# Value product by seven products per 256 tokens, with its weight planes made in the last key step

## Chip, cores and metric

The kernel runs on all 8 cores of one Trainium2 chip. Each core computes one of the 8 sequences of the batch alone; no data passes between cores. The time is the device time of the slowest core in microseconds (us).

## Reference

Input x is (8, 4096, 1024) in float32. Cut to what matters here:

```python
# layer part 1 (RWKV block), per sequence of 4096 tokens, D = 1024, F = 4096
xn  = layer_norm(x);  k, v, r = mixed(xn) @ w_key, @ w_value, @ w_recept
x1  = x + (wkv(w, u, k, v) * sigmoid(r)) @ w_output
xn2 = layer_norm(x1)
fk  = mixed(xn2) @ f_w_key            # (4096, 4096)
fr  = mixed(xn2) @ f_w_recept         # (4096, 1024)
vk  = square(relu(fk)) @ f_w_value    # the value product: (4096, 4096) @ (4096, 1024)
y1  = layernorm(x + x1 + sigmoid(fr) * vk)
# layer part 2 (gated feed-forward, int weights / 127, hidden 3072)
h   = silu(y1 @ wg.T) * (y1 @ wu.T)
out = layernorm(y1 + h @ wd.T)
```

## The kernel before

The instruction streams are written by hand, one function per engine and stage; counting semaphores carry every dependence, and each engine takes its list strictly in order. The stages follow one another:

- A (`a_*`): key, value and receptance of the attention part, 8 steps of 512 tokens. The wkv scan (`w_*`) runs along in units.
- C (`c_*`): 16 steps of 256 tokens: output product, second layer norm, the key product `f_w_key` in 8 groups of 512 columns (L899), relu and square, receptance (L916). Squared keys go to memory as `fk2_d`, sigmoids as `sfr_tm`, x1 as `x1_tm`. In `ACT_SQ` groups ScalarE squares, in the others VectorE (`c_relu2`, L974).
- P (`p_*`), the value stage: 32 steps of 128 tokens. Each step is two products (output columns 0 to 511 and 512 to 1023) of 32 matmuls 128x512, stationary the squared keys of 128 tokens, moving the value weights `fwv_sb`, which lie in SBUF as bfloat16 (8 loads by GpSimd's queue, `fwv_load`). The first two steps are interleaved by weight chunk (L1230), the rest is L1241. VectorE adds x and x1 (L1251), multiplies the product by the sigmoid on the way out of PSUM (L1257), adds (L1260), takes statistics (L1274 to L1277), GpSimd the inverse root (L1280, L1282), VectorE applies it (L1263). ScalarE makes the bfloat16 copy with signs (`p_yb`) and stores y1. SP loads keys (`p_fk_load`, 1 MB each, four buffers), x1, x and the sigmoids, and in step 11 issues the 16 transposes of `g_yt_load(0)`.
- G and D (`g_*`, `d_*`), four groups of 1024 tokens: gate and up products (L1531), then the down product in four units of 256 tokens (L1594, the first of them also L1621). Both stages already use the scheme of seven products for a 2x2 block of operands: sums of the operand quarters are formed first ("planes", "token planes"), seven products are accumulated, and the quarters of the result are put together while PSUM is emptied (`d_add`, L1809). The token planes of a group are made by VectorE in `g_plane` (L1441, L1443, L1446, L1449) from the transposed y1, which ScalarE's queue fetches by 16 transposing DMAs (L1432) when a group's gate product is done.

In unit v of a down stage VectorE's list before the change contains

```python
                d_r7(e, i, v)
                d_c4(e, i, v)
                if more:
                    g_plane(e, i + 1, v - 1)
                d_r4(e, i, v - 1)
                d_stats(e, k - 1)
                d_r6(e, i, v)
```

so plane sum 0 stands in the second unit (v = 1), sums 1 and 2 in the third and fourth, and sum 3 behind r5 of the fourth. `r1` to `r7` are the evictions, each of which lets a later product reuse a bank; `c1` to `c4` are the operand sums.

## Time and profile before

| what | value |
|---|---|
| median of 3 runs | 2567.43 us (2566.65 to 2906.6) |
| the profiled execution, device time | 2588.75 us |
| its span, slowest core (core 2) | 2587.2 us |
| spans of the 8 cores | 2532.7 to 2587.2 us |
| TensorE busy | 2436.3 us, 94% |
| VectorE busy | 1708.3 us, 66% |
| ScalarE busy | 1027.4 us, 40% |
| GpSimd busy | 472.6 us, 18% |
| mean granted clock, core 2 | 0.971 |

The profiler records one execution, on the slowest of its cores. Busy shares are means over stages with different limits. Matmuls are pipelined: one lasts 379 ns in the records although the next starts earlier, so their rate is read from the starts. A hole is idle time between two merged rows of the timeline; the bracket tells what ended it. A granted clock of 1.00 is TensorE's full speed.

### The profile page before, as it was taken

The numbers are of one execution on the slowest core, as the hardware profiler recorded it, in microseconds if no ns is written. First come the engines' busy times: TensorE is split into PE (matmuls) and PEld (weight loads), VectorE is DVE, ScalarE is ACT, GpSimd is POOL, SyncE is SP. The second block draws the span as 40 slices with busy tenths as digits, with TensorE's granted clock in tenths as the row PEclk, the third lists the DMA queues.
The fourth block names the chain that finished last, engine by engine and source line by source line (L and its number), as shares of the span: only waits on it lengthen the run. The fifth ranks groups of instructions, "written<-read, shape, count | busy, mean of one in ns | idle before, by whom it ended". The sixth has DMA issues, their size and how long they took to land.

```text
span 2587.2 us, 42570 instructions; the slowest of 8 cores (2532.7 to 2587.2 us)
## 1 busy us (share of the span) xinstructions
PE 2436.3 (94%) x13248; PEld 1313.7 (51%) x13248; DVE 1708.3 (66%) x2406; ACT 1027.4 (40%) x1554; POOL 472.6 (18%) x809
## 2 busy tenths in 40 slices
PE   5999999689999999999999999999899989989997
PEld 2444444466767767676444444444344434434443
DVE  5778786478787887632444544588677677767775
ACT  5556653356667666553000100255034204402420
POOL 2121221111111111010000000144023203312320
PEclk8889999899999999999999999999999999999999
DMA  9569879865655656477778778397635725553532
GB/s 203 183 187 244 232 221 216 204 192 189 199 196 186 204 186 205 163 166 193 229 232 239 241 239 267 110 152 128 133 82 87 138 86 90 85 144 82 90 74 90
DMA packets 284333, 439.04 MB, mean 170 GB/s; under 512 B 49104, under 2 KB 153552, under 8 KB 284112
## 3 DMA queue, kind: packets, MB, share of 16 engines
q1 hardware_dynamic: 180976, 248.59, 30.7%
q0 software_dynamic: 36416, 83.89, 20.7%
q10 hardware_dynamic: 66720, 103.83, 11.7%
q8 instruction: 111, 1.82, 0.3%
q14 instruction: 110, 0.90, 0.1%
HBM read 352.37 MB, written 159.38 MB: 198 GB/s over the span
## 4 chain that ended last, share of the span: by engine, by line
PE 64%; DVE 11%; DMA 9%; issue 6%; ACTq 3%; ACT 3%; SPq 2%; DVEq 1%; POOL 0%; POOLq 0%
PE psum L1531 22%; PE psum L1241 14%; PE psum L487 9%; PE psum L1594 8%; PE psum L899 6%; DMA arena<-x 4%; ACTq L1432 3%; DMA arena<-w_d 3%; DVE arena L259 2%; DVE arena L265 2%; DVE arena L974 2%; DMA w_d<-arena 1%; DVE arena L990 1%; PE psum L938 1%; DVE arena L982 1%
## 5 line engine op out<-in xcount | busy, mean ns | idle before, releaser
L1531 PE MATMUL psum<-arena 128*128 128x512 bf16 x2688 | 582.7, 379 | 3.7 <-ACT arena L1716 2.3
L899 PE MATMUL psum<-arena 128*128 128x256 bf16 x4096 | 463.0, 273 | 36.7 <-DVE arena L974 36.6
L899 PEld LDWEIGHTS psum<-arena 128*128 128x128 bf16 x4096 | 399.9, 98 | 91.3 <-issue 41.6
L1531 PEld LDWEIGHTS psum<-arena 128*128 128x128 bf16 x2688 | 262.6, 98 | 322.1 <-issue 7.6
L1241 PE MATMUL psum<-arena 128*128 128x512 bf16 x1920 | 416.4, 380 | 2.8 <-DVE arena L1257 2.8
L487 PE MATMUL psum<-arena 128*128 128x512 bf16 x1536 | 375.5, 404 | 20.5 <-ACT arena L659 7.4
L1594 PE MATMUL psum<-arena 128*128 128x512 bf16 x1296 | 290.1, 386 | 30.7 <-DVE arena L1809 27.3
L1241 PEld LDWEIGHTS psum<-arena 128*128 128x128 bf16 x1920 | 188.2, 98 | 230.9 <-issue 5.5
L487 PEld LDWEIGHTS psum<-arena 128*128 128x128 bf16 x1536 | 156.9, 103 | 214.0 <-issue 111.2
L1594 PEld LDWEIGHTS psum<-arena 128*128 128x128 bf16 x1296 | 127.3, 99 | 192.8 <-issue 47.9
L1716 ACT ACTIVATE arena<-psum 128x512 f32<-128x512 f32 x96 | 57.3, 597 | 402.4 <-PE psum L1531 401.8
L1088 ACT ACTIVATE arena<-psum 128x1024 f32<-128x1024 f32 x128 | 130.3, 1018 | 145.5 <-PE psum L899 145.5
L259 DVE TENSOR_TENSOR_SCAN arena<-arena 128x513 f32<-128x513 f32 x128 | 149.8, 1213 | 53.8 <-DMA arena<-w_d 47.1
L1294 ACT ACTIVATE arena<-arena 128x512 bf16<-128x512 f32 x32 | 20.2, 630 | 391.6 <-DVE arena L1263 391.1
L974 DVE SCALAR_TENSOR_TENSOR arena<-psum,arena 128x1024 bf16<-128x1024 f32 x80 | 97.7, 1222 | 105.1 <-ACT arena L1088 104.0
L1280 POOL TENSOR_SCALAR arena<-arena 128x1 f32<-128x1 f32 x66 | 14.9, 225 | 763.5 <-DVE arena L1277 762.2
L1251 DVE SCALAR_TENSOR_TENSOR arena<-arena 128x1024 f32<-128x1024 f32 x32 | 39.2, 1225 | 172.2 <-DMA arena<-x 172.2
L938 PE MATMUL psum<-arena 128*128 128x512 bf16 x512 | 119.5, 393 | 18.2 <-DMA arena<-y_d 7.1
L505 DVE SCALAR_TENSOR_TENSOR arena<-arena 128x512 bf16<-128x512 f32 x192 | 130.1, 746 | 0.6
L1809 DVE SCALAR_TENSOR_TENSOR arena<-psum,arena 128x512 f32<-128x512 f32 x112 | 77.4, 691 | 66.0 <-PE psum L1594 62.3
L1786 DVE SCALAR_TENSOR_TENSOR arena<-psum,arena 128x512 f32<-128x512 f32 x96 | 66.3, 691 | 78.3 <-PE psum L1531 78.3
L916 PE MATMUL psum<-arena 128*128 128x512 bf16 x512 | 113.1, 379 | 0.0
(127 smaller groups left out, 2878.3 us busy)
## 6 DMA issues: line engine op xcount, KB each, us to landing
w_d<-arena SPq DMA_DIRECT2D x96, 512.0 KB, 5.3
arena<-w_d SPq DMA_DIRECT2D x64, 768.0 KB, 6.2
arena<-x SPq DMA_DIRECT2D x68, 512.0 KB, 7.8
fk_d<-arena ACTq DMA_DIRECT2D x128, 256.0 KB, 3.1
arena<-fk_d SPq DMA_DIRECT2D x32, 1024.0 KB, 8.9
arena<-wg POOLq DMA_DIRECT2D x48, 512.0 KB, 5.3
arena<-wu POOLq DMA_DIRECT2D x48, 512.0 KB, 5.3
x_tm<-arena ACTq DMA_DIRECT2D x32, 512.0 KB, 3.2
```

The costliest lines, as they stand in the source:

```text
L259: e.tensor_tensor_scan(AB[:, a, 0:513], dw[:, b:b + 1].to_broadcast([128, 513]), w[:, a, 7:520], 0.0, ALU.mult, ALU.add).then_inc(W_sc, 1)
L487: ins = e.matmul(bank[n % 6], w_sb[p][oc // 4][:, kc, oc % 4 * 128:oc % 4 * 128 + 128], mx[p][:, kc, :], start=(kc == 0), stop=(kc == DC - 1))
L505: e.scalar_tensor_tensor(mx[p][:, dc, :], dn[:, dc, :], P["tm" + p][:, dc:dc + 1], xn[:, dc, 0:512], ALU.mult, ALU.add).then_inc(done, 1)
L899: ins = e.matmul(fkb[2 * (g % 2) + j // 2][:, :, j % 2, :], fwk_sb[g][:, kc, j * 128:j * 128 + 128], mk2[i % 2][:, kc, :], start=(kc == 0) ...
L916: ins = e.matmul(bank[6 - 2 * q + oh], mr2[i % 2][:, kc, q * 128:q * 128 + 128], fwr_sb[:, kc, oh * 512:oh * 512 + 512], start=(kc == 0), ...
L938: ins = e.matmul(out_bank(i, q, oh), yc2[i % 2][:, kc, q * 128:q * 128 + 128], wo_sb[:, kc, oh * 512:oh * 512 + 512], start=(kc == 0), sto ...
L974: e.scalar_tensor_tensor(fst[n % 4], ps[:, b:b + 2, :].rearrange("p b x -> p (b x)"), 0.0, rt2[n % 2], ALU.max, ALU.mult).then_inc(C_sv, 1)
L1088: e.activation(rt2[n % 2], ps[:, b:b + 2, :].rearrange("p b x -> p (b x)"), AF.Relu).then_inc(C_re, 1)
L1241: ins = e.matmul(bank[2 * s + oh], fkq[q % 4][:, fc, :], fwv_sb[:, fc, oh * 512:oh * 512 + 512], start=(fc == 0), stop=(fc == FC - 1))
L1432: e.dma_start(yp[:, j, :], yb_d[r, 128 * dc:128 * dc + 128], transpose=True).then_inc(G_yt, 16)
L1531: ins = e.matmul(out, w[:, 128 * c:128 * c + 128], yp[:, yj + c, :], start=(first and c == 0), stop=(c == 3), skip_group_check=True)
L1594: ins = e.matmul(out, left[:, c, :], wd_plane(right, c)[:, 0, :], start=(first and c == 0), stop=(c == NH - 1), skip_group_check=True)
```

## The change

The value stage is rebuilt on the scheme of seven products. A unit is 256 tokens (two halves of 128) by 4096 keys (two halves of 16 chunks) by 1024 outputs (two halves of 512). `p_product` is 16 matmuls 128x512, and a unit has seven of them. Four key blocks A11, A22, A21, A12 of 512 KB are loaded per unit into six block buffers. VectorE forms c1 to c4 from them. ScalarE copies products 2, 7 and 5 out of PSUM (`p_copy`), VectorE adds 6, 1 and 3 to these copies and multiplies product 4 by the sigmoid (`p_r4`). The sigmoid product of the other three quarters and the sum x + x1 go to GpSimd (`p_mult`, `p_sum`). The weight planes (16 of 20 plane sums) are made by VectorE between the squares of the last key step, the other four at the start of the value stage. The transposes of `g_yt_load(0)` are issued two at a time at the ends of units 5 to 12; the token planes of the first group are made in the last value unit, and the first gate product stands between the last two value products. In the down stages plane sum 0 goes to the third unit, behind c1 of the fourth, and sums 1, 2 and 3 go to the fourth. Several buffers change place. The waits at the head of `g_vector` are gone.

```diff
-            if i == NC - 1:
-                p_fk_load(e, 0)
-                p_fk_load(e, 1)
+            if i == NC - 1:
+                for j in (0, 2, 1, 3):
+                    p_fk_load(e, 0, j)
+                p_fk_load(e, 1, 0)
...
     def fwv_load(e, j):
-        n = FC // 8
-        e.dma_start(fwv_sb[:, n * j:n * j + n, :], fwv_h.rearrange("(c p) o -> p c o", p=128)[
-            :, n * j:n * j + n, :]).then_inc(P_w[j], 16)
+        w, (kh, oh) = wraw[j // 2], ((0, 0), (0, 1), (1, 1), (1, 0))[j // 2]
+        c = 16 * kh + 8 * (j % 2)
+        e.dma_start(w[:, 8 * (j % 2):8 * (j % 2) + 8, :],
+                    fwv_h.rearrange("(c p) o -> p c o", p=128)[:, c:c + 8, 512 * oh:512 * oh + 512]
+                    ).then_inc(P_w[j // 2], 16)
...
+    def c_last_vector(e):
+        i = NC - 1
+        c_relu2(e, i, 0)
+        p_plane(e, 0)
+        p_plane(e, 1)
+        c_relu2(e, i, 2)
+        for n in range(2, 6):
+            p_plane(e, n)
+        c_relu2(e, i, 4)
+        p_plane(e, 6)
+        p_plane(e, 7)
+        c_relu2(e, i, 5)
+        p_plane(e, 8)
+        p_plane(e, 9)
+        c_relu2(e, i, 6)
+        for n in range(10, 16):
+            p_plane(e, n)
...
+    def p_fk_load(e, v, j):
+        m = 4 * v + j
...
+        elif j == A11:
+            e.wait_ge(P_pm, pcount(v - 2, 6))
+            e.wait_ge(P_sp, 4 * (v - 2) + 3)
+        elif j == A22:
+            e.wait_ge(P_pm, pcount(v - 2, 4))
+            e.wait_ge(P_sp, 4 * (v - 2) + 4)
+        elif j == A21:
+            e.wait_ge(P_pm, pcount(v - 1, 2))
+            e.wait_ge(P_sp, 4 * (v - 1) + 3)
+        else:
+            e.wait_ge(P_pm, pcount(v - 1, 7))
+            e.wait_ge(P_sp, 4 * (v - 1) + 2)
...
     def p_sync(e):
...
+        p_fk_load(e, 1, A22)
+        for v in range(NV):
+            more = v + 1 < NV
+            if v >= 1 and more:
+                p_fk_load(e, v + 1, A11)
+            if more:
+                p_fk_load(e, v + 1, A21)
+            p_x_load(e, 2 * v)
+            if more:
+                p_fk_load(e, v + 1, A12)
+            if v >= 1 and more:
+                p_fk_load(e, v + 1, A22)
+            p_x_load(e, 2 * v + 1)
+            if 5 <= v < 13:
...
+                for dc in (2 * (v % 4), 2 * (v % 4) + 1):
+                    g_yt_load(e, 0, (v - 5) // 4, dc)
...
+    def p_gpsimd(e):
+        p_sum(e, 0)
+        p_sum(e, 1)
+        for v in range(1, NV):
+            p_mult(e, 2 * v - 2)
+            if v >= 2:
+                p_sum(e, 2 * v - 1)
+            p_mult(e, 2 * v - 1)
...
+            p_rstd(e, 2 * v - 2)
...
+            p_rstd(e, 2 * v - 1)
+            p_sum(e, 2 * v)
...
     def p_tensor(e):
...
+        p_p2(e, 0)
+        p_p7(e, 0)
+        p_p6(e, 0)
+        p_p5(e, 0)
+        p_p1(e, 0)
+        for v in range(1, NV):
+            p_p2(e, v)
+            p_p3(e, v - 1)
+            p_p7(e, v)
+            p_p4(e, v - 1)
+            p_p6(e, v)
+            p_p5(e, v)
+            p_p1(e, v)
+        p_p3(e, NV - 1)
+        g_p6(e, 0)
+        p_p4(e, NV - 1)
...
+    def p_c2(e, v):
...
+        e.scalar_tensor_tensor(fk(v, A21), fk(v, A21), -1.0, fk(v, A22), ALU.mult, ALU.subtract
+                               ).then_inc(P_sp, 1)
...
+    def p_c4(e, v):
...
+        e.scalar_tensor_tensor(pc4, pc3, -1.0, fk(v, A12), ALU.mult, ALU.subtract
+                               ).then_inc(P_sp, 1)
...
     def p_vector(e):
...
+        for v in range(1, NV):
+            last = v == NV - 1
+            p_c1(e, v)
+            p_c2(e, v)
+            p_r3(e, v - 1)
+            p_c3(e, v)
+            p_residual(e, 2 * v - 2)
+            p_stats(e, 2 * v - 2)
+            if last:
+                e.wait_ge(P_pm, pcount(v, 2))
+                g_plane(e, 0, 0)
+            p_r4(e, v - 1)
+            p_apply(e, 2 * v - 2)
+            p_residual(e, 2 * v - 1)
+            p_r6(e, v)
+            p_stats(e, 2 * v - 1)
+            if last:
+                g_plane(e, 0, 1)
+            p_c4(e, v)
+            p_apply(e, 2 * v - 1)
+            p_r1(e, v)
+        g_plane(e, 0, 2)
+        p_r3(e, NV - 1)
+        g_plane(e, 0, 3)
+        g_combine(e, 0)
+        p_r4(e, NV - 1)
+        p_residual(e, NQ - 2)
+        p_stats(e, NQ - 2)
+        p_residual(e, NQ - 1)
+        p_stats(e, NQ - 1)
+        p_apply(e, NQ - 2)
+        p_apply(e, NQ - 1)
...
     def d_vector(e, i):
...
                 d_c2(e, i, v)
+                if v == 3 and more:
+                    g_plane(e, i + 1, 1)
                 d_r3(e, i, v - 1)
...
                 d_c4(e, i, v)
-                if more:
-                    g_plane(e, i + 1, v - 1)
+                if v == 3 and more:
+                    g_plane(e, i + 1, 2)
                 d_r4(e, i, v - 1)
...
                 d_c1(e, i, v + 1)
+                if v == 2 and more:
+                    g_plane(e, i + 1, 0)
```

## Rows read from the trace of the kernel before

**Rows 1.** The page's busy time (share of the span) and instructions of each engine.

```profile
PE 2436.3 (94%) x13248; PEld 1313.7 (51%) x13248; DVE 1708.3 (66%) x2406; ACT 1027.4 (40%) x1554; POOL 472.6 (18%) x809
```

**Rows 2.** Timeline of TensorE, value stage: start, us, line, count, [idle before <-releaser].

```profile
1212.23 27.79 PE L1230 MATMUL psum<-arena 128*128 128x512 bf16 x128
...
1239.86 165.92 PE L1241 MATMUL psum<-arena 128*128 128x512 bf16 x768
...
1408.58 250.49 PE L1241 MATMUL psum<-arena 128*128 128x512 bf16 x1152 [2.80 <-DVE arena L1257]
...
1658.90 8.17 PE L1531 MATMUL psum<-arena 128*128 128x512 bf16 x36
...
1668.30 5.64 PE L1531 MATMUL psum<-arena 128*128 128x512 bf16 x24 [1.23 <-DVE arena L1780]
...
1676.24 131.51 PE L1531 MATMUL psum<-arena 128*128 128x512 bf16 x608 [2.30 <-ACT arena L1716]
```

**Rows 3.** The same timeline in the four down stages.

```profile
1847.93 41.35 PE L1594 MATMUL psum<-arena 128*128 128x512 bf16 x180 [9.14 <-DVE arena L1809]
...
2076.03 41.65 PE L1594 MATMUL psum<-arena 128*128 128x512 bf16 x180 [5.67 <-DVE arena L1809]
...
2305.55 41.24 PE L1594 MATMUL psum<-arena 128*128 128x512 bf16 x180 [6.44 <-DVE arena L1809]
...
2504.37 62.32 PE L1594 MATMUL psum<-arena 128*128 128x512 bf16 x288
```

**Rows 4.** Table by stretches: busy (count) per engine, granted clock, DMA share, GB/s.

```profile
1212.00:1659.00 447.00, 444.20 (x2051) 200.93 (x2050) 196.26 (x257) 35.06 (x61) 28.39 (x66) 1.00 0.76 231
...
1240.00:1330.00 90.00, 90.00 (x419) 40.79 (x417) 44.69 (x61) 8.04 (x14) 6.28 (x16) 1.00 0.84 259
...
1844.00:1889.00 45.00, 41.07 (x180) 18.17 (x180) 33.69 (x49) 0.00 (x0) 3.88 (x10) 0.90 0.25 94
```

**Rows 5.** Timeline: the transposes issued by SP and ScalarE, and VectorE's wait.

```profile
1369.61 24.48 SPq L1432 DMA_TRANSPOSE arena<-yb_d  x16
...
1812.88 28.99 ACTq L1432 DMA_TRANSPOSE arena<-yb_d  x16
...
1843.43 1.23 DVE L1441 TENSOR_TENSOR arena<-arena 128x2048 bf16<-128x2048 bf16 x1 [10.74 <-DMA arena<-yb_d]
```

**Rows 6.** Groups of VectorE: line, forms, count, busy us, mean ns, idle before.

```profile
L1257 DVE SCALAR_TENSOR_TENSOR arena<-psum,arena 128x512 f32<-128x512 f32 x64 | 42.2, 688 | 36.9 <-PE psum L1241 18.7 <-PE psum L1230 12.9 <-DVE arena L1251 5.4
...
L1260 DVE SCALAR_TENSOR_TENSOR arena<-arena 128x1024 f32<-128x1024 f32 x32 | 39.2, 1225 | 3.3
...
L1263 DVE TENSOR_SCALAR arena<-arena 128x1024 f32<-128x1024 f32 x32 | 26.0, 813 | 40.5 <-POOL arena L1282 40.5
...
L1274 DVE BATCH_NORM_STATS2 arena<-arena 128x6 f32<-128x512 f32 x64 | 44.4, 694 | 10.1 <-DVE arena L1809 6.8
...
L1277 DVE BATCH_NORM_AGGREGATE arena<-arena 128x2 f32<-128x12 f32 x64 | 13.4, 209 | 7.0 <-DVE arena L1275 0.5
```

**Rows 7.** Timeline: VectorE and GpSimd at the same time, two places.

```profile
610.84 1.28 DVE L265 SCALAR_TENSOR_TENSOR arena<-arena 128x1024 f32<-128x1024 f32 x1
...
611.21 1.06 POOL L242 TENSOR_SCALAR arena<-arena 128x2 f32<-128x2 f32 x1 [0.25 <-POOL arena L248]
...
1675.02 1.15 POOL L1526 TENSOR_TENSOR arena<-arena 128x512 bf16<-128x512 f32 x1 [0.57 <-DVE arena L1786]
...
1675.06 1.66 DVE L1417 TENSOR_TENSOR arena<-arena 128x1024 bf16<-128x1024 bf16 x1
```

**Rows 8.** Timeline of the last key step: last weight quarter's issue, key matmuls.

```profile
1167.70 1.49 POOL L872 DMA_DIRECT2D arena<-fwv  x2 [15.23 <-PE psum L954]
...
1177.38 28.11 PE L899 MATMUL psum<-arena 128*128 128x256 bf16 x256
```

**Rows 9.** Landing of the eight weight loads, line L872.

```profile
DMA to landing us min/median/max: 11.2/16.8/25.8
```

**Rows 10.** Landing of the 32 key loads of 1 MB, line L1178.

```profile
DMA to landing us min/median/max: 6.6/8.9/19.1
```

More of the change, by code:

```diff
@@ L994, in c_vector @@
         c_first_vector(e)
-        for i in range(1, NC):
-            v, more, w = c_unit(i), i < NC - 1, c_units(i) > 0
+        for i in range(1, NC - 1):
+            v, more, w = c_unit(i), True, c_units(i) > 0
             w4 = c_units(i) == 4
@@ L1451, in g_sync @@
     def g_sync(e):
-        e.wait_ge(P_mm, 2 * NQ)
-        for s in range(2):
-            e.wait_ge(P_to[s], 16 * (NQ // 2))
+        for s in range(4):
+            e.wait_ge(P_to[s], 16 * (NQ // 4))
         for i in range(NG):
@@ L1657, in g_tensor @@
     def g_tensor(e):
-        g_p6(e, 0)
         for i in range(NG):
```

470 lines of the change are left out of this document (316 added, 154 removed).

## The prediction, made before the change was run

> **What bounds the kernel now.** I read, in this order: the page's busy shares and its chain by line; TensorE's timeline over the value stage and over the four down stages; the table by stretches for clock and DMA; the transposes and who waits for them; last the durations of single operations. TensorE is busy for 94% of the span [rows 1], and the chain by line is mostly its matmuls: time comes from fewer matmuls or from fewer holes between them.
>
> The value stage (L1230, L1241) runs from 1212.23 to 1659.07 us, 446.8 us for 2048 matmuls [rows 2]. Its first 128 start 27.63 us ahead of the next group, so one 128x512 matmul takes 0.2158 us at full clock; 2048 are 442.0 us. The other 4.8 are one hole: 2.80 us for VectorE's eviction, and a second part in which 1152 matmuls last 250.5 instead of 249.0, with a short slow-clock piece around it. That hole comes from the 16 transposes that SP issues in one block of 24.5 us [rows 5], behind which the residual loads stand.
>
> The down stages have a hole that is no work at all. In three of the four, TensorE stops in the second unit for 9.14, 5.67 and 6.44 us, and the 180 matmuls after it last 41.35, 41.65 and 41.24 us [rows 3], where 180 x 0.2158 is 38.85; the granted clock in that stretch is 0.90 [rows 4], so part of them ran at the lower of its two levels. The fourth stage, which has no next group to fetch, runs its 288 matmuls in 62.32 without a hole [rows 3]. The reader is to see the cause in rows 5: ScalarE's queue issues 16 transposes over 29 us from 1812.88, and VectorE waits 10.74 us for the last in the plane sum L1441, which is queued ahead of the evictions that TensorE needs.
>
> **The change, part by part.** The sum is made against the profiled execution, 2588.75 us (span 2587.2), which is 21.3 over the median of 2567.43; I carry the difference over to the median.
>
> (a) Fewer matmuls. Per 256 tokens 7 products of 16 replace 128 matmuls of the same shape: 112, and over 16 units 1792 instead of 2048. 256 x 0.2158 = -55.2 us, all of it on the path, as TensorE was hardly idle here. The new unit is 112 x 0.2158 = 24.2 us.
>
> (b) Transposes. SP now issues them two at a time at the ends of units 5 to 12; at 24.48/16 = 1.5 us each [rows 5] that is 3 us of a 24.2 us unit in which SP has some ten other issues. The hole of (the 4.8 us above) goes: -4.8 in this execution; cores 0 and 6, which I looked at too, show hardly any hole there, so I count -2 for the median.
>
> (c) VectorE's new unit. Four evictions at 0.69, two residuals at 1.23, two statistics at 0.69+0.68+0.21, two applies at 0.81 [rows 6]: 10.0 us. Two bf16 sums of 2048 elements at 1.22 (the plane sum of rows 5 has that form). The two others (second and fourth key sum) are scalar_tensor_tensor on bf16, of which the trace has none: 1.22 is the lower end; the upper is 2.29, by the step from 512 elements (0.69) to 1024 (1.23). I take 2.29, since every scalar_tensor_tensor here costs the same whatever its output type. Sum 17.0 of 24.2 us. GpSimd gets a product of 1024 and one of 512 elements and two sums of 1024; at 1.15 us per 512 [rows 7] that is 8.1, with the two small root steps some 9.7. These two engines exclude each other: a sum of VectorE that usually takes 0.69 lasts 1.66 when a GpSimd operation is under way, and a GpSimd step of 0.3 lasted 1.06, to the end of VectorE's scalar_tensor_tensor with two operands in SBUF [rows 7]. So of VectorE's operations only evictions and statistics (5.9 us) run beside GpSimd: VectorE needs at most 17.0 + 9.7 - 5.9 = 20.8, under 24.2. The Trainium skill (SBUF — State Buffer, section "SBUF: two separate sides") has the same as an exclusive lock of the whole instruction, for perf-mode and two-input operations alike; it speaks against giving GpSimd products here, and by it the bound is the 20.8 above, and no more.
>
> I laid the operations of one unit out in time (0 = end of the last product before it). p3 needs the eviction of p1 and has p2 (3.45 us) between; p4 needs r3 and has p7 between; p1 needs r6 and has p5 between. Each eviction is 0.69 plus some 0.15 of latency, so each has 2.6 us to spare. With locks counted, c1 ends at 3.1, c2 at 7.7, c3 at 11.2, r6 at 18.1 (wanted by 20.7), c4 at 22.1, the last apply at 23.7, just ahead of r1 at 24.3. I put +1 for stray waits; 0 to 5.
>
> (d) Key blocks. Four loads of 0.5 MB in place of two of 1 MB, six buffers. The tight one is A21: its buffer is free at the end of c3 (11.2) and c1 of the next unit wants it at about 25.5, so it has 14 us; a load of twice the size lands in 6.6 to 19.1, median 8.9 [rows 10]. Traffic: the stage moves the same bytes, 231 GB/s over 447 us, in some 390: 265 GB/s; one stretch of 90 us already ran at 259 with a DMA share of 0.84 and a full clock [rows 4]. Nothing to add. The Trainium skill (DMA: Bandwidth & Descriptors, section "Bandwidth") wants transfers of at least 1 MiB; halving them speaks against this change. Here the kernel's own 512 KB loads are the ones that share those 259 GB/s, so I give it weight only as a rival.
>
> (e) The last key step. Sixteen plane sums of 1.22 (19.5 us) join five squares of 1.23 on VectorE, inside 28.1 us of key matmuls and 7 us of receptance [rows 8]. A square stands at most one pair of planes behind (2.4 us), group g+2 wants it about 2.4 us later; the last six planes run beside the receptance product and end near 1212, where p7 wants them at 1215.5. The fourth weight quarter is issued at 1167.7 and lands by 1167.7+25.8 = 1194 [rows 8, 9]; it is wanted at 1201. Its rows are half as long as before, so it may be later: 0 to +5, I take +1. The fifth plane set (4.9 us) stands ahead of p1, which has p6 and p5 in front: hidden.
>
> (f) From value to gate. In the last unit p3 follows p1 at once and waits for r1 (0.85, or 2.5 with the three extra plane sums and the lock); then the first gate product wants all four token planes, the last of which runs behind r3: another 2. Behind the last eviction VectorE owes two residuals, two statistics and two applies, 8.6 us with the root step, where before it owed one set (the hole pair of 1.23 and 2.30, in all 17.3 us for 60 matmuls that need 12.9: 4.4 lost [rows 2]). Laid out, the gate's second p1 waits 3.3, its p4 1.9, and 2.5 behind ScalarE's copies: 7.7 + 4.6 - 4.4 = +8. Bounds +3 (short bf16 form) and +13.
>
> (g) Down stages. The first plane sum moves from unit 2 to unit 3, behind the first key sum of unit 4: 10.5 products of 2.6 us past the 1843.4 at which the last transpose had landed [rows 5], less the 9.1 of the hole, so at about 1861, with 18 us of room. The three stretches give back 9.14+5.67+6.44 = 21.25, and 2.5+2.8+2.4 = 7.7 of slow clock: -28.9. Unit 4 gets three sums (3.7 us) in place of two; VectorE has there about 13.3+3.7+1.8 = 18.8 beside 84 x 0.2158 = 18.1 of matmuls, so up to 0.7 each: +1 in all, 0 to +4. Next late after the hole is the reload of an output tile behind its store, which has 3 us and more.
>
> Sum: -55.2 - 4.8 + 1 + 1 + 8 - 28.9 + 1 = -78, which makes 2511 for this execution. For the median, with -2 for (b): -75, **2492 us**, 2.9% faster. A measurement of this kernel tells about 2% from no change.
>
> **The rivals.** *R1: VectorE and GpSimd become the bound.* For: the lock, VectorE full from 11 to 24 us in my layout, waits for root steps in it. Against: 20.8 of 24.2. If dependences stretch the unit to 26.5: 15 x 2.3 = +35, 2527. Chance 0.14.
>
> *R2: the hole in the down stages only shrinks.* The transposes or the output reloads end later than 1843 + 18 now that nothing waits for them. For: every later load of that stage was so far covered by the hole. Against: 18 us of room, and a fourth stage without transposes that has no hole. Half the 28.9 stays: 2507; all of it: 2521. Chance 0.08.
>
> *R3, slower: the six-buffer loop.* c3 frees the A21 buffer, SP (in order, behind the x loads) reloads it, c1 and c2 and c3 of the next unit need it. The loop is the landing plus some 10.3 us; it takes over from the matmuls when landings pass 14, and cancels the whole gain when they pass 19 (15 units x 5). At 21 us the unit is 31.3: 2492 + 107 = 2599. For: one landing of 19.1 [rows 10] and the halved transfers. Against: median 8.9 for twice the bytes. Chance 0.04.
>
> **How the numbers follow.** Forecast 0.72, its own range 2478 to 2509 (from +3 and the lower ends, to +13 with +5 and +5). R1 0.14, R2 0.08, R3 0.04, and 0.02 that the seven products bring no shorter stage at all. For eight in ten the range takes in the middle of R1: 2478 to 2528. Over 2% faster is below 2516: the forecast, a fifth of R1, over half of R2: 0.79. Within 2%: 0.16. Slower: 0.05.
>
> **What the profile after would show.** Value stage: 1792 matmuls in about 388 us, no hole over 1 us between its second and fifteenth unit; if VectorE precedes most holes and its busy share nears 0.9, R1 holds; if c1 waits for a key load, R3. bf16 scalar_tensor_tensor at 2.3 us. At the gate's start holes of some 12 us in all. In every down stage 288 matmuls in 62 to 64 us at clock 1.00, and no wait of L1441's successor for the transposes. What would prove me wrong: a steady hole once per unit.

## The result, and the profile after

The changed kernel takes 2492.97 us (median of 4 runs, 2491.53 to 2494.02) against 2567.38 for the kernel before on the same chip: a ratio of 0.9711, 95% interval 0.9692 to 0.973. The forecast was 2492. Its total came out within 1 us, but by luck: the stages below give some 6 us less than the sum had, and some 6 us from outside them make up for it. The profiled execution took 2493.6 us, span 2492.1 on core 6, cores 2469.3 to 2492.1. Executions in which one die ran at a lower clock are left out of the ratios and, but for the kernel before, of the medians of the table below.

The busy time of the page answers to [rows 1]: 256 matmuls fewer, VectorE at 75% where it had 66%, GpSimd at 26% where it had 18%.

```profile
PE 2353.6 (94%) x12992; PEld 1282.4 (51%) x12992; DVE 1861.6 (75%) x2458; ACT 1053.5 (42%) x1602; POOL 658.8 (26%) x873
```

TensorE's timeline over the value stage (L1330) and the start of the gate stage (L1836) answers to [rows 2]: start, us, line, count, idle time before and what ended it.

```profile
1188.09 141.87 PE L1330 MATMUL psum<-arena 128*128 128x512 bf16 x656
1330.22 51.96 PE L1330 MATMUL psum<-arena 128*128 128x512 bf16 x240 [0.27 <-DVE arena L1488]
1382.50 34.93 PE L1330 MATMUL psum<-arena 128*128 128x512 bf16 x160 [0.32 <-DMA arena<-fk_d]
1418.83 152.11 PE L1330 MATMUL psum<-arena 128*128 128x512 bf16 x704 [1.39 <-ACT arena L1602]
1575.39 6.36 PE L1330 MATMUL psum<-arena 128*128 128x512 bf16 x16 [4.46 <-DVE arena L1488]
1584.01 1.51 PE L1836 MATMUL psum<-arena 128*128 128x512 bf16 x4 [2.25 <-DVE arena L1755]
1585.31 4.86 PE L1330 MATMUL psum<-arena 128*128 128x512 bf16 x16
1590.01 6.21 PE L1836 MATMUL psum<-arena 128*128 128x512 bf16 x28
1599.99 1.02 PE L1836 MATMUL psum<-arena 128*128 128x512 bf16 x4 [3.78 <-DVE arena L1731]
1602.59 139.50 PE L1836 MATMUL psum<-arena 128*128 128x512 bf16 x632 [1.57 <-DVE arena L2092]
```

The first four rows are the steady units: 1760 matmuls from 1188.09 to 1570.93 us, 382.8 us where 1760 x 0.2158 is 379.8. Three small holes, 1.98 us, are all there is in fifteen units of this core. On the other cores the same stretch takes from 380.0 (core 7, no hole) to 386.1 us (core 5, 4.72 us of holes), 382.9 on the mean. Then come four holes, 12.1 us, around the last unit. From 1570.93 to 1742.09 there are 700 matmuls, which need 151.1 us and here take 171.2: 20.1 lost, of which the holes are 12.1 and the rest is slow clock behind them.

The stretches of 288 matmuls in the four down stages, which answer to [rows 3], have no hole left:

```profile
1749.57 62.32 PE L1902 MATMUL psum<-arena 128*128 128x512 bf16 x288
...
1969.48 62.32 PE L1902 MATMUL psum<-arena 128*128 128x512 bf16 x288
...
2189.39 62.32 PE L1902 MATMUL psum<-arena 128*128 128x512 bf16 x288
...
2409.31 62.32 PE L1902 MATMUL psum<-arena 128*128 128x512 bf16 x288
```

The table by stretches (columns as in [rows 4]) shows the clock. The value stage moves 257 GB/s at a full clock; the 31 us behind the last steady unit run at a granted 0.83; a down stage has 1.00 where a stretch of it had 0.90.

```profile
1188.00:1571.00 383.00, 380.88 (x1762) 171.69 (x1759) 316.31 (x280) 60.72 (x107) 197.99 (x124) 1.00 0.95 257
1571.00:1602.00 31.00, 19.59 (x68) 7.54 (x68) 21.23 (x25) 3.61 (x7) 12.03 (x9) 0.83 0.47 154
...
1749.00:1812.00 63.00, 62.89 (x292) 28.30 (x290) 47.22 (x68) 0.00 (x0) 5.45 (x12) 1.00 0.49 134
```

VectorE's groups from 1213 to 1550 us, thirteen to fourteen units (columns as in [rows 6]), and below them the landing of the key loads, line L1246, which answers to [rows 10]:

```profile
L1519 DVE TENSOR_SCALAR arena<-arena 128x1024 f32<-128x1024 f32 x28 | 44.1, 1575 | 22.5 <-POOL arena L1575 22.5
L1456 DVE SCALAR_TENSOR_TENSOR arena<-arena 128x2048 bf16<-128x2048 bf16 x13 | 43.9, 3378 | 13.2 <-DMA arena<-fk_d 12.6
L1508 DVE SCALAR_TENSOR_TENSOR arena<-arena 128x1024 f32<-128x1024 f32 x28 | 41.6, 1485 | 2.2 <-POOL arena L1320 2.2
L1475 DVE SCALAR_TENSOR_TENSOR arena<-arena 128x2048 bf16<-128x2048 bf16 x14 | 32.1, 2292 | 0.4
L1466 DVE TENSOR_TENSOR arena<-arena 128x2048 bf16<-128x2048 bf16 x14 | 28.3, 2021 | 0.0
```

```profile
DMA to landing us min/median/max: 4.0/10.3/16.6
```

L1475, the fourth key sum, always takes 2.29 us. That is the value taken for scalar_tensor_tensor on bfloat16, of which the trace before had none. L1456 is the same instruction on other buffers and has a mean of 3.38, L1466 has 2.02 where its form takes 1.22, the apply L1519 1.58 where [rows 6] has 0.81. What stretches them is GpSimd, as the experiments below show for the apply and for short sums.

In the last key step of this core the planes ran as laid out. VectorE ends the fourth quarter of them at 1187.4, and TensorE goes from the receptance (L919) into the value stage with no hole. On three other cores it does not go so well: TensorE waits for the squares (L977) or ScalarE (L1117), 3.09 us on core 5, 1.60 on core 2, 1.60 in two holes on core 4. From the start of the last 256 key matmuls to the first value product the eight cores take 35.9 us on the mean, 34.9 in the kernel before, where no core has a hole there.

```profile
1181.18 7.07 PE L919 MATMUL psum<-arena 128*128 128x512 bf16 x32
...
1182.80 4.63 DVE L1434 TENSOR_TENSOR arena<-arena 128x2048 bf16<-128x2048 bf16 x4
```

Since a total is set by whichever core is late in that execution, the comparisons below use means over the eight cores of one profiled execution each, for three stretches: first value product to first gate product, that to the first down product, and from there to the start of the last down matmul. The matmuls alone would need 532.3 us for the first two together in the changed kernel (2460 x 0.2158, and the hole of 1.43 at the first down product) and 587.5 before.

| kernel | median us | ratio to before (95%) | value to gate | gate to down | sum | down |
|---|---|---|---|---|---|---|
| before | 2567.38 | | 444.3 | 151.0 | 595.3 | 763.6 |
| changed | 2492.97 | 0.9711 (0.9692 to 0.973) | 394.4 | 160.3 | 554.7 | 735.4 |
| down_sums_back | 2521.08 | 0.9831 (0.98 to 0.9862) | 394.3 | 158.9 | 553.2 | 766.8 |
| down_sums_only | 2534.45 | 0.9884 (0.9865 to 0.9903) | 443.9 | 150.7 | 594.6 | 736.1 |
| last_unit_order | 2490.2 | 0.9705 (0.9679 to 0.9731) | 386.2 | 163.3 | 549.5 | 735.3 |
| last_unit_and_tail | 2485.8 | 0.9702 (0.968 to 0.9724) | 385.8 | 164.1 | 549.9 | 735.2 |
| short_key_sums | 2484.23 | | 388.4 | 159.2 | 547.6 | 735.4 |
| a21_late | 2617.13 | | 504.7 | 158.3 | 663.0 | 735.4 |
| transposes_at_once | 2505.52 | | 408.6 | 159.0 | 567.6 | 735.2 |
| last_tiles_on_vector | 2493.26 | | 387.1 | 166.4 | 553.5 | 735.2 |
| sums_on_vector | 2484.14 | 0.9716 (0.966 to 0.9772) | 390.1 | 161.1 | 551.2 | 736.1 |
| signs_in_evictions | 2481.28 (of two) | 0.9686 (0.962 to 0.9752) | 389.6 | 159.7 | 549.3 | 735.5 |
| signs_and_order | 2481.28 | 0.9711 (0.9638 to 0.9783) | 386.4 | 164.0 | 550.4 | 735.2 |
| signs_and_sums | 2489.55 | 0.97 (0.9682 to 0.9717) | 388.5 | 161.7 | 550.2 | 735.9 |

The medians come from several series, each with its own runs of the kernel before: the kernel before took 2565.02 beside the first four experiments, 2563.91 beside the next four, 2556.78 beside the next three and 2566.09 beside the last, so medians of different series differ by some 10 us for the same kernel. How far the stage sums can be trusted shows where the code is the same: 554.7 and 553.2, 595.3 and 594.6; from gate to down 160.3, 158.9, 158.3 and 159.0 in four kernels with the same code there. A difference of 1.5 us in a sum, or of 2 in one stretch, says nothing.

### The profile page after: what moved, and what is told of

It is laid out like the page before. It is cut to its first block, busy times and chain, and to the rows that moved or that the text cites. A ratio compares the mean times of both kernels' runs of the same rounds, so it can differ in the third digit from the quotient of the medians.

```text
span 2492.1 us, 42982 instructions; the slowest of 8 cores (2469.3 to 2492.1 us)
## 1 busy us (share of the span) xinstructions
PE 2353.6 (94%) x12992; PEld 1282.4 (51%) x12992; DVE 1861.6 (75%) x2458; ACT 1053.5 (42%) x1602; POOL 658.8 (26%) x873
## 4 chain that ended last, share of the span: by engine, by line
PE 63%; DVE 13%; DMA 11%; issue 6%; ACT 3%; SPq 1%; POOL 1%; DVEq 1%; ACTq 1%; POOLq 0%
PE psum L1836 23%; PE psum L1902 11%; PE psum L1330 9%; PE psum L486 8%; PE psum L902 7%; DMA arena<-x 4%; DMA arena<-w_d 3%; DVE arena L258 2%; DMA arena<-fk_d 2%; DVE arena L264 2%; DVE arena L977 2%; DVE arena L993 1%; DMA w_d<-arena 1%; PE psum L941 1%; DVE arena L985 1%
## 5 line engine op out<-in xcount | busy, mean ns | idle before, releaser
L1836 PE MATMUL psum<-arena 128*128 128x512 bf16 x2688 | 585.8, 380 | 7.6 <-DVE arena L1731 3.8
L902 PEld LDWEIGHTS psum<-arena 128*128 128x128 bf16 x4096 | 401.0, 98 | 89.3 <-issue 38.1
L1836 PEld LDWEIGHTS psum<-arena 128*128 128x128 bf16 x2688 | 263.3, 98 | 327.9 <-issue 15.1
L1330 PE MATMUL psum<-arena 128*128 128x512 bf16 x1792 | 392.0, 382 | 6.5 <-DVE arena L1488 4.7
L486 PE MATMUL psum<-arena 128*128 128x512 bf16 x1536 | 350.8, 385 | 20.7 <-ACT arena L658 15.1
L1902 PE MATMUL psum<-arena 128*128 128x512 bf16 x1296 | 282.3, 379 | 9.1 <-DVE arena L2121 5.7
L1330 PEld LDWEIGHTS psum<-arena 128*128 128x128 bf16 x1792 | 175.9, 98 | 222.7 <-issue 15.6
L486 PEld LDWEIGHTS psum<-arena 128*128 128x128 bf16 x1536 | 151.5, 99 | 196.7 <-issue 35.8
L1902 PEld LDWEIGHTS psum<-arena 128*128 128x128 bf16 x1296 | 126.0, 98 | 164.7 <-issue 14.6
L2023 ACT ACTIVATE arena<-psum 128x512 f32<-128x512 f32 x96 | 57.3, 597 | 360.1 <-PE psum L1836 359.5
L258 DVE TENSOR_TENSOR_SCAN arena<-arena 128x513 f32<-128x513 f32 x128 | 149.9, 1213 | 56.5 <-DMA arena<-w_d 50.0
L977 DVE SCALAR_TENSOR_TENSOR arena<-psum,arena 128x1024 bf16<-128x1024 f32 x80 | 97.7, 1222 | 92.5 <-ACT arena L1111 92.2
L1573 POOL TENSOR_SCALAR arena<-arena 128x1 f32<-128x1 f32 x66 | 45.1, 684 | 375.3 <-DVE arena L1570 373.3
L941 PE MATMUL psum<-arena 128*128 128x512 bf16 x512 | 118.5, 391 | 21.9 <-DMA arena<-y_d 12.8
L1602 ACT ACTIVATE arena<-psum 128x512 f32<-128x512 f32 x48 | 27.3, 596 | 206.0 <-DMA y_tm<-arena 131.7
L919 PE MATMUL psum<-arena 128*128 128x512 bf16 x512 | 113.1, 379 | 0.0
L1312 POOL TENSOR_TENSOR arena<-arena 128x1024 f32<-128x1024 f32 x32 | 79.0, 2469 | 119.9 <-DMA arena<-sfr_tm 119.9
## 6 DMA issues: line engine op xcount, KB each, us to landing
arena<-fk_d SPq DMA_DIRECT2D x64, 512.0 KB, 10.3
```

The costliest lines, as they stand in the source:

```text
L258: e.tensor_tensor_scan(AB[:, a, 0:513], dw[:, b:b + 1].to_broadcast([128, 513]), w[:, a, 7:520], 0.0, ALU.mult, ALU.add).then_inc(W_sc, 1)
L486: ins = e.matmul(bank[n % 6], w_sb[p][oc // 4][:, kc, oc % 4 * 128:oc % 4 * 128 + 128], mx[p][:, kc, :], start=(kc == 0), stop=(kc == DC - 1))
L902: ins = e.matmul(fkb[2 * (g % 2) + j // 2][:, :, j % 2, :], fwk_sb[g][:, kc, j * 128:j * 128 + 128], mk2[i % 2][:, kc, :], start=(kc == 0) ...
L919: ins = e.matmul(bank[6 - 2 * q + oh], mr2[i % 2][:, kc, q * 128:q * 128 + 128], fwr_sb[:, kc, oh * 512:oh * 512 + 512], start=(kc == 0), ...
L941: ins = e.matmul(out_bank(i, q, oh), yc2[i % 2][:, kc, q * 128:q * 128 + 128], wo_sb[:, kc, oh * 512:oh * 512 + 512], start=(kc == 0), sto ...
L977: e.scalar_tensor_tensor(fst[n % 4], ps[:, b:b + 2, :].rearrange("p b x -> p (b x)"), 0.0, rt2[n % 2], ALU.max, ALU.mult).then_inc(C_sv, 1)
```

## Experiments

Each starts from the changed kernel unless it says otherwise.

**The two parts apart.** down_sums_back puts the plane sums of the down stages back where they stood; down_sums_only is the kernel before with only these moved.

```diff
-                if v == 3 and more:
-                    g_plane(e, i + 1, 1)
                 d_r3(e, i, v - 1)
...
-                if v == 3 and more:
-                    g_plane(e, i + 1, 2)
+                if more:
+                    g_plane(e, i + 1, v - 1)
                 d_r4(e, i, v - 1)
...
                 d_c1(e, i, v + 1)
-                if v == 2 and more:
-                    g_plane(e, i + 1, 0)
```

> The changed kernel with the token-plane sums of the down stages at their old places (sum 0 in the second unit). Theory: the wait for the transposes is all of the down stages' share. From the first to the last down product the eight cores took 763.6 us on average before and 735.3 after, so putting the sums back costs 28, and gives about 2521 us (2515 to 2527), with three holes of 5 to 10 us on TensorE in the second units. Rival: the holes belonged to the old value stage's buffers or to queued stores, and do not come back: under 2500.

> The kernel before with only the sums of the down stages moved, the value stage left as it was. Theory: the two parts add up, so 2567 - 28 = 2539 us (2535 to 2544); each down stretch of 288 matmuls lasts 62.3 us. Rival: the moved sums need the change's buffer layout or its shorter queues: 2550 or more.

Measured: 28 us slower than the changed kernel (31 by the ratios), and 31 us faster than the kernel before. TensorE's timeline of down_sums_back (core 2) has the old hole again, in the same place; in the third group it is 10.96 us:

```profile
1776.06 41.41 PE L1902 MATMUL psum<-arena 128*128 128x512 bf16 x176 [4.90 <-DVE arena L2121]
...
2007.12 41.92 PE L1902 MATMUL psum<-arena 128*128 128x512 bf16 x176 [8.59 <-DVE arena L2121]
```

By stage the move is worth 31.4 us one way (766.8 to 735.4) and 27.5 the other (763.6 to 736.1); the value stage doesn't notice it. The parts add up, and R2 is out.

**The order of the last unit.** In the last unit the fourth key sum and the eviction r1, for which TensorE waits, are moved ahead of the statistics and the apply of the tile before.

```diff
             p_r6(e, v)
+            if last:
+                p_c4(e, v)
+                g_plane(e, 0, 1)
+                p_r1(e, v)
+                g_plane(e, 0, 2)
+                g_plane(e, 0, 3)
+                p_stats(e, 2 * v - 1)
+                p_r3(e, v)
+                p_apply(e, 2 * v - 1)
+                continue
...
```

> In the last value unit VectorE takes c4, plane 1, r1, planes 2 and 3, statistics, r3, apply, in place of statistics, plane 1, c4, apply, r1, plane 2, r3, plane 3. Theory: between value and gate some 19.7 us are lost where 4.3 were before, because r1 and plane 3 come late on VectorE (holes of 4.46 and 2.25) and because the matmuls behind a hole run at the lower clock (some 4.7). With r1 at its earliest the first hole is about 1, the second about 0: 2493 - 9 = 2484 us. Rival: what is lost is set by VectorE's total work up to the first gate products, so the hole only moves behind the last eviction: -3 or less, 2490 or more.

Measured: 8.2 us shorter up to the first gate product, 3.0 longer behind it. TensorE's timeline (core 4; the first row is p3 behind r1):

```profile
1566.33 3.61 PE L1330 MATMUL psum<-arena 128*128 128x512 bf16 x15 [1.13 <-DVE arena L1488]
...
1577.24 1.02 PE L1841 MATMUL psum<-arena 128*128 128x512 bf16 x4 [1.70 <-ACT arena L2028]
1580.83 6.73 PE L1841 MATMUL psum<-arena 128*128 128x512 bf16 x19 [2.57 <-DVE arena L1739]
1590.24 1.02 PE L1841 MATMUL psum<-arena 128*128 128x512 bf16 x4 [2.68 <-DVE arena L1736]
```

The hole of 4.46 is 1.12 or 1.13 on all eight cores, and its 16 matmuls run at full pace (3.61 us for 6.36). So the wait for r1 was one of order: r1 stood behind an apply. A part comes back as 1.70, 2.57 and 2.68 behind the last unit, since VectorE owes the work that was postponed. The net is 5.2 us (554.7 to 549.5), between the 9 of the theory and the 3 of the rival; in the ratio (0.9705 to 0.9711) it does not show.

> The order of the last unit as in the run before this one, and behind it the residual and statistics of the first of the last two tiles and the second gate combine moved ahead of the last eviction. Theory: four operations less (5 us) stand between the last eviction and what the gate product waits for, so the hole of 3.78 falls to about 1: 2479 us. Rival: the gate's start is held by ScalarE's copies, so no gain over the run before (2484).

last_unit_and_tail goes on in the same way behind the last unit: the residual and statistics of the first of the last two tiles and the second combine of gate weights ahead of r4, and the last statistics behind an apply.

```diff
         g_combine(e, 0)
-        p_r4(e, NV - 1)
         p_residual(e, NQ - 2)
         p_stats(e, NQ - 2)
+        g_combine(e, 1)
+        p_r4(e, NV - 1)
         p_residual(e, NQ - 1)
+        p_apply(e, NQ - 2)
         p_stats(e, NQ - 1)
-        p_apply(e, NQ - 2)
```

It gives 549.9 against 549.5: nothing, which is its rival's number. In VectorE's timeline the three combine sums, moved forward, take 2.34, 2.83 and 1.45 us beside GpSimd and later, alone, 0.40, 0.68 and 0.69. That this is where the gain went is not shown; the next run asks.

**Is it the lock?** last_tiles_on_vector starts from last_unit_and_tail and takes GpSimd's last two sigmoid products and its last sum over to VectorE.

> The kernel last_unit_and_tail (2485.8) with the products of the last two tiles and the last residual sum on VectorE in place of GpSimd. Theory: in the transition VectorE's short instructions are stretched by GpSimd's that run at the same time (the combines took 2.34, 2.83 and 1.45 us where 0.42 to 0.69 is their own time), so that without them the holes of 2.54 and 3.42 us shrink: 2481 (2478 to 2484), stretch from first value to first down product 545. Rival: it is VectorE's own queue that is late, and the products add some 3 us to it: 2486 to 2490.

VectorE's timelines of the two kernels, first last_unit_and_tail, then last_tiles_on_vector:

```profile
1575.85 2.34 DVE L1737 TENSOR_TENSOR arena<-arena 128x512 bf16<-128x512 bf16 x1
1578.12 2.83 DVE L1738 TENSOR_TENSOR arena<-arena 128x1024 bf16<-128x1024 bf16 x1
```

```profile
1579.68 0.69 DVE L1317 TENSOR_TENSOR arena<-arena 128x512 f32<-128x512 f32 x1 [7.37 <-DMA arena<-sfr_tm]
...
1582.15 0.42 DVE L1738 TENSOR_TENSOR arena<-arena 128x512 bf16<-128x512 bf16 x1
```

Both theories missed what decided. With GpSimd silent the same sum takes 0.42 instead of 2.34, so the lock is what stretched it. But the last product needs sigmoids that land only at 1579.6, and the wait for them, which in the changed kernel is GpSimd's (5.38 us there), now stands at the head of VectorE's queue for 7.37 us: 553.5, 3.6 longer than without the step. The edit moved a wait together with the work.

**The price of the two key sums.** short_key_sums writes c2 and c4 as plain additions. It leaves out their signs, so its value product is not the reference's.

```diff
-        e.scalar_tensor_tensor(fk(v, A21), fk(v, A21), -1.0, fk(v, A22), ALU.mult, ALU.subtract
-                               ).then_inc(P_sp, 1)
+        e.tensor_tensor(fk(v, A21), fk(v, A21), fk(v, A22), ALU.add).then_inc(P_sp, 1)
```

> Each of the two key sums of a unit written as scalar_tensor_tensor (2.29 us for 128x2048 bf16 in the changed kernel) becomes a plain addition (1.22 us for the like third sum), so VectorE has 2.1 us less to do in each of the 15 units. The signs of these two sums are left out, so that the value product is not the reference's. Theory: the form's price lies in slack (VectorE's own work is 17.0 of 24.2 us), and only the last unit shows some of it, so 2490 (2486 to 2494), with the stretch from the first value product to the first down product 2 to 4 us shorter. Rival: VectorE or the port it shares with GpSimd bounds the unit; then 15 units give back a good part of 15 x 2.1 us: 2470 or less.

TensorE's timeline (core 4; a few of the 1776 records are missing from it):

```profile
1188.86 380.03 PE L1330 MATMUL psum<-arena 128*128 128x512 bf16 x1725
1570.73 3.61 PE L1330 MATMUL psum<-arena 128*128 128x512 bf16 x15 [1.84 <-DVE arena L1486]
```

On that core the fifteen steady units have no hole at all, and r1's is 1.84. The mean gain of 7.1 us is more than the 2 to 4 expected, and far from the 15 x 2.1 = 32 by which VectorE's work shrank. Only 2.8 us of it come from the steady units (382.9 to 380.1 on the mean of the cores); 3.2 come from the last unit, and the 1.1 behind the gate is within the spread. VectorE is not the bound of a steady unit: its slack swallows nine tenths of the 32 us.

**The lock in steady units.** sums_on_vector takes the sums x + x1 out of GpSimd's list and gives them to VectorE (2.4 us more per unit).

```diff
     def p_residual(e, k):
+        p_sum(e, k)
```

> All the residual sums (x plus x1, two of 128x1024 f32 per unit) on VectorE in place of GpSimd. GpSimd has then some 4.7 us less per unit, VectorE 2 x 1.2 us more, and what is left for the lock between them is only the products and root steps. Theory: the steady unit is bound by TensorE and VectorE has spare in it (17.0 us of its own work of 24.3, now 19.4), so the sum of the two effects is small: first value product to first gate product 394 (391 to 399), total 2493 (2488 to 2500). Rival R1 with VectorE's own work as the bound: the unit stretches by 0.5 us or more, 15 x 0.5 = +8 or more: 2501 or more. Rival R1 with the lock as the bound: the stretch shrinks to 388 or less, 2487 or less.

Measured: 390.1 to the first gate product, under the 391 at which the theory's range began and over the 388 of the lock's rival. The median of 2484.14 is in that rival's range, but the kernel before is 10.6 us faster in this series too, and the ratio (0.9716) is that of the changed kernel. Timeline of core 4, TensorE, then one apply of VectorE:

```profile
1179.84 380.03 PE L1324 MATMUL psum<-arena 128*128 128x512 bf16 x1760
1562.91 5.30 PE L1324 MATMUL psum<-arena 128*128 128x512 bf16 x16 [3.04 <-DVE arena L1482]
...
1588.95 1.86 PE L1831 MATMUL psum<-arena 128*128 128x512 bf16 x4 [6.37 <-DVE arena L1726]
```

```profile
1561.24 0.81 DVE L1514 TENSOR_SCALAR arena<-arena 128x1024 f32<-128x1024 f32 x1 [0.54 <-POOL arena L1570]
```

The steady units are without a hole on all eight cores although VectorE has more to do, and the apply takes 0.81 us, the mean of 28 of them too, where it took 1.58. The lock is not gone: the second key sum still takes 3.55 us beside GpSimd's products. At the end the kernel pays: two sums more stand behind the last eviction, and the hole there is 6.37 for 3.78. So VectorE's own work is not the bound. Taking away GpSimd's sums is worth 2.9 us in fifteen steady units (382.9 to 380.0) and 4.3 up to the gate; in the sum of both stretches 3.5 are left.

**The loop of key buffers.** a21_late moves one wait:

```diff
-            e.wait_ge(P_sp, 4 * (v - 1) + 3)
+            e.wait_ge(P_sp, 4 * (v - 1) + 4)
```

> One wait changed: the reload of a unit's key block waits for the fourth key sum in place of the third. That lengthens the loop third sum, load, first sum of the next unit. In the changed kernel the fourth sum ends some 3 to 8 us behind the third, and a key load lands at a median of 10.3 us. Theory: the spare of the loop is smaller than that, so that units stretch by a few us each: 15 x 2 to 7 us, so 2520 to 2600, and VectorE's second sum shows idle time ended by the key loads in nearly all units. Rival: the loop has room for it, as the prediction put it (a landing of up to 14 us is free): 2493 to 2500.

VectorE's second key sum, and TensorE's timeline of core 0:

```profile
L1456 DVE SCALAR_TENSOR_TENSOR arena<-arena 128x2048 bf16<-128x2048 bf16 x14 | 32.5, 2320 | 118.2 <-DMA arena<-fk_d 118.2
```

```profile
1509.62 25.70 PE L1330 MATMUL psum<-arena 128*128 128x512 bf16 x112 [6.28 <-DMA arena<-fk_d]
1541.33 26.90 PE L1330 MATMUL psum<-arena 128*128 128x512 bf16 x112 [6.00 <-DMA arena<-fk_d]
```

124 us slower, above the theory's range: the fourth sum ends not 3 to 8 but 12.8 us behind the third (1461.72 and 1448.95). That could have been read beforehand, as the two end 11.7 us apart in the changed kernel (1423.68 and 1411.98). From 1246.44 to 1671.06 the unit takes 32.7 us, 8.5 more than 24.2. So the loop had 12.8 - 8.5 = 4.3 us to spare. The prediction's formula, 14 less the landing, gives 14 - 10.3 = 3.7 with the landing of the changed kernel. The loop is not quite the prediction's, however. The wait stands mostly at the second key sum (118.2 us), which asks for A22, and less at the first (39.9 us), which asks for A21: SP issues A22 behind A21, the x loads and A12, so a late A21 pushes it. In the changed kernel too all of VectorE's waits for key loads, 0.6 to 22.8 us by core, are at the second sum. That 4.3 and 3.7 are so close is therefore no proof of the formula. R3 did not happen, but its limit is some 4 us away, by this estimate.

**The transposes.** transposes_at_once issues all sixteen at the fifth unit.

```diff
-            if 5 <= v < 13:
...
-                for dc in (2 * (v % 4), 2 * (v % 4) + 1):
-                    g_yt_load(e, 0, (v - 5) // 4, dc)
+            if v == 5:
...
+                for h in range(2):
+                    for dc in range(DC):
+                        g_yt_load(e, 0, h, dc)
```

> The sixteen transposes of the first gate tile, issued two at a time in eight units, are issued in one block at the fifth unit. Two of them took SyncE 4.1 to 5.2 us, so sixteen take it 33 to 42 us, in which no key load goes out. Theory: the units at hand run on what has landed and then wait; a hole of 10 to 25 us, so 2510 (2500 to 2518). Rival: the block hides behind the buffers that are loaded ahead, as spreading them would then have been worth nothing: 2493 within 3 us, or the hole that the kernel before had, about 5 us: 2498.

SP's row in the changed kernel, then the timeline of transposes_at_once (SP and TensorE, core 5):

```profile
1398.41 4.50 SPq L1739 DMA_TRANSPOSE arena<-yb_d  x2
```

```profile
1325.97 24.07 SPq L1739 DMA_TRANSPOSE arena<-yb_d  x16
...
1357.89 9.45 PE L1330 MATMUL psum<-arena 128*128 128x512 bf16 x32 [6.88 <-DMA arena<-fk_d]
1368.43 3.61 PE L1330 MATMUL psum<-arena 128*128 128x512 bf16 x16 [1.09 <-DMA arena<-fk_d]
```

The block takes 24.07 us, not the 33 to 42 expected, and costs 12.9 us (554.7 to 567.6), inside the theory's range. In the kernel before, with four buffers of 1 MB, all that the value stage lost on the mean was 2.3 us (444.3 less 442.0 of matmuls) and 4.8 on its profiled core. That the smaller buffers make the difference is argued, not shown. Spread out, the transposes cost TensorE at most the waits for key loads, which are 0.3 us on the profiled core, 0.9 and 2.2 on cores 4 and 5, none elsewhere.

**Towards a faster kernel.** signs_in_evictions has the plain key sums; r6, r3, r1 and r4 take over the signs, and two weight planes are made otherwise.

```diff
-            e.tensor_tensor(w4p[:, c, :], b21, b22, ALU.add).then_inc(W_pl, 1)
+            e.scalar_tensor_tensor(w4p[:, c, :], b21, -1.0, b22, ALU.mult, ALU.subtract
+                                   ).then_inc(W_pl, 1)
...
-            e.tensor_tensor(w1p[:, c, :], b11, b22, ALU.add).then_inc(W_pl, 1)
+            e.tensor_tensor(w1p[:, c, :], b21, w4p[:, c, :], ALU.add).then_inc(W_pl, 1)
```

> The value product with all three dependent key sums as plain additions; their signs are carried by the evictions, by a fourth weight plane made with its sign turned (four scalar_tensor_tensor of 2.29 us in place of four sums of 1.22) and by the fifth plane made from two others. VectorE has 2.1 us less in each unit and 4.3 more in the last key step. Theory: as with short key sums, first value product to first down product 547.6, total 2484, plus 0 to 4 us if the longer planes hold up the last key step: 2486 (2482 to 2490). Rival: the gain of short_key_sums came from its values or from chance, and this gives 2493.

> signs_in_evictions with the order of last_unit_order in the last unit (549.5 us from first value to first down product by itself, against 547.6 for short key sums by itself and 554.7 for the changed kernel). Theory: the two gains overlap, since both shorten what the last unit waits for, and about half of the smaller adds up: 545 us, total 2482 (2478 to 2487). Rival, fully additive: 542.4, 2478 or less.

> signs_in_evictions and sums_on_vector in one: plain key sums, residual sums on VectorE. VectorE's own work in a steady unit is then 17.0 - 2.1 + 2.4 = 17.3 us, and GpSimd has only the products and root steps. Alone they bring the stretch from first value to first down product from 554.7 to 549.3 and 551.2 us, and the part of it before the first gate product from 394.4 to 389.6 and 390.1, with no hole in the steady units of the latter. Theory: what is left before the gate is the wait of the last unit (3.0 us with the longer fourth key sum), which the shorter sum takes down to about 2, so that 388 and 549 (547 to 551) come out, and a ratio to the kernel before of 0.967 to 0.971. Rival, additive: 545.8 or less.

Measured: 549.3, 550.4 and 550.2. signs_in_evictions repeats most of the gain of short_key_sums (5.4 of 7.1). Neither combination adds to it. For signs_and_order the theory (545) was too hopeful; for signs_and_sums it held, with 550.2 in its 547 to 551 and 388.5 before the gate where it had 388. The additive rivals (542.4, 545.8) are out, and so is the rival by which short_key_sums owed its gain to its wrong values. What one edit takes off the stretch ahead of the gate (386 to 390) comes back behind it (160 to 164), where r3, r4, two residuals, the last statistics and applies wait for VectorE in any order. In total time the variants with a ratio lie at ratios of 0.9686 to 0.9716 with intervals that all overlap 0.9711. Only by stage, 3.5 to 5.4 us, are they shorter than the changed kernel; that they are faster is not shown.

## Why the prediction was right, and where it was wrong

**(a) Fewer matmuls, right.** 55.2 us less matmul time; the steady units take 382.9 us on the mean for 379.8.

**(b) Transposes, right.** The old hole is gone. A pair took SP 4.50 us, not 3, which is hidden but for the waits named above. Not foreseen, and against the sign that no steady hole would exceed 1 us: one of 1.39 by ScalarE's copies (L1602), which wait 131.7 us in 13 times for the store of y1 to free their buffer, mostly without harm. No experiment was made on it.

**(c) VectorE's new unit, right but for its bound.** 2.29 us for the new form is confirmed. Over the 14 units of the groups above, the stretched instructions cost 14 x (1.09 + 0.80 + 0.19) + 28 x (0.76 + 0.26) = 57.7 us, 4.1 per unit (0.19 is the first key sum L1450, mean 1.41). With 17.0 of its own that makes 21.1 of 24.2 us, about the 20.8 that the prediction had as the most; in the table by stretches, where the overlap of neighbours is not counted twice, VectorE is busy 316.31 of 383 us, or 20.0 per unit. One premise was low: GpSimd is busy 197.99 of 383 us, 12.5 per unit and not 9.7, partly because VectorE stretches its instructions in turn (L1573 takes 1.20 us on the mean and 0.56 alone). Evictions and statistics run beside it at their own price, as written (0.68 to 0.69 us). R1 has the lock right and the consequence wrong: the steady units lose 2.9 us on the mean, where +1 was put and 35 would be R1, as sums_on_vector and short_key_sums show by taking just that away.

**(d) Key blocks, right in the result and less safe than written.** A landing of 8.9 was read for twice the size, and it is 10.3. VectorE waits for key loads 8 times, 13.6 us in all, and TensorE 0.3. The tight block is not A21, as written, but A22, which is issued behind it. The Trainium skill (DMA: Bandwidth & Descriptors, section "Bandwidth") asks for transfers of at least 1 MiB; here the halved loads did not land sooner, and the DMA share is 0.95 at 257 GB/s where it was 0.84 at 259 [rows 4]. So the trace leans its way, but TensorE's time was not set by it.

**(e) The last key step, right.** +1 was put there. The profiled core shows 0; the mean of the eight cores is +1.1 (34.88 to 35.94), from 0 to 5 by core. In the executions of the experiments with the same code there it is 0 to +1.1, so it varies from one execution to the next.

**(f) From value to gate: the term that was mis-sized.** It was put at +8, with bounds of +3 and +13. On the profiled core 20.1 us are lost, so 20.1 - 4.4 = +15.7, outside its bounds. Over the eight cores the loss of the whole stretch went from 595.3 - 587.5 = 7.8 to 554.7 - 532.3 = 22.4, so +14.6, where -2 for (b), +1 for (c) and +8 make +7. The steady units have little of this (2.9 lost, where the value stage lost 2.3), so that the transition has +14.0 on the mean too, where +8 was put. The holes are not what was missed: 7.7 + 4.6 = 12.3 us of them were laid out, and there are 12.1, only elsewhere. In front of the first gate product stand 4.46 and 2.25, where 2.5 and 2 were put, and behind it 3.78 and 1.57 for 7.7. What was put at nothing, without a reason, is the slow matmuls behind the holes, 20.1 - 12.1 = 8.0 us.

The first hole is longer because of the lock on short instructions, which was counted with the plane sums and not for the apply. The apply ahead of r1 was stretched by 2.75 - 0.81 = 1.94 us, and 4.46 less that is the 2.5 that was put. In sums_on_vector, where it takes 0.81, the hole is 3.04. Here are VectorE and GpSimd on the same timeline:

```profile
1571.65 2.33 POOL L1312 TENSOR_TENSOR arena<-arena 128x1024 f32<-128x1024 f32 x1
...
1571.79 2.75 DVE L1519 TENSOR_SCALAR arena<-arena 128x1024 f32<-128x1024 f32 x1 [0.54 <-POOL arena L1575]
1574.46 0.68 DVE L1488 SCALAR_TENSOR_TENSOR arena<-psum,arena 128x512 f32<-128x512 f32 x1
...
1583.68 2.57 DVE L1731 TENSOR_TENSOR arena<-arena 128x512 bf16<-128x512 bf16 x1
...
1599.43 0.42 DVE L1731 TENSOR_TENSOR arena<-arena 128x512 bf16<-128x512 bf16 x1
```

GpSimd's sum starts 0.14 us ahead of the apply, which then takes 2.75 for 0.81; r1 stands behind it, and TensorE behind r1. The combine L1731 takes 2.57 under the next GpSimd sum (1583.63 to 1585.97) and 0.42 alone. In a steady unit p2 and the following products cover such a delay; here p3 follows p1 at once. The Trainium skill (SBUF — State Buffer, section "SBUF: two separate sides") has whoever starts first keep the port for the whole instruction, and the trace agrees. The 8.0 us are the clock: the 16 matmuls behind the hole of 4.46 take 6.36 us, those of the next row 4.86, where such a row takes 3.61 at full pace, and the stretch has a granted clock of 0.83. I priced holes, and not what comes behind them.

**(g) Down stages, right.** -27.9 was put there; the means over the cores give 735.4 - 763.6 = -28.2, and down_sums_only -27.5 by itself.

**Why the total agrees all the same: by luck.** By stage the change brings 554.7 - 595.3 - 28.2 = -68.8 us, where the sum had -75; the +1.1 of the last key step is not in this and makes the gap larger. The medians differ by 74.4. Of the 5.6 us between, 2.2 are there because the value stage starts at 1178.6 on the mean where it started at 1180.8, and 3.4 lie in which core is late: the mean of the eight spans fell by 71.0 (2553.1 to 2482.0). The early start is no merit of the change. down_sums_only, whose code up to the value stage is that of the kernel before, starts it at 1176.1 on the mean and 1187.2 at the latest, so the 1180.8 and 1212.2 of the kernel before belong to that one execution. What makes up for (f) is chance between executions, as far as the runs show.

One sum of the prediction does not come out: the lower ends of its terms give 2484, not the 2478 at which its own range begins. The measured 2492.97 lies inside either way.

## What to carry to other kernels

Where stages meet, the cover that hides a wait in steady state is missing: lay out the last unit and the one behind it by themselves, instruction by instruction on the busiest helper engine, with the longest instruction of the engine that shares its port in front of each. Price a hole in TensorE with the slower matmuls behind it, as a range: here 0 to 2.9 us for the 16 matmuls behind one hole (3.61 to 6.53 us). When work is moved to another engine, its wait moves too; when a loop over buffers has its spare written down as a number, one moved wait measures it.

## What the hardware showed that was not expected

- A GpSimd instruction on one element per partition (L1575) took 2.40 us instead of 0.56 when it started 0.31 us behind VectorE's fourth key sum; an apply on VectorE took 2.75 for 0.81. In both directions the instruction took three to four times its own time.
- Loads of half the size landed later: median 10.3 us for 512 KB, 8.9 for 1 MB [rows 10], at 257 and 231 GB/s and a DMA share of 0.95 and 0.76, so that the size alone is not shown to be the cause.
- Sixteen transposes in a block take SP 24.07 us, 1.5 each; spread in pairs they have a median of 2.49 each, and a pair took 4.50.
- Behind holes of 4.46 and 2.25 us, 16 matmuls took 6.36 and 4.86 us; behind one of 1.13 us they took 3.61. The length of the hole does not settle it: behind the same 3.04 us in sums_on_vector they took 5.30 on core 4 and 3.61 on core 1.
